# Loops over three samples: head aligned to a fetch block, closing branch hinted

## The chip, the cores and the metric

The kernel runs on one core of one Trainium2 chip. The metric is the time of one execution on the device in microseconds; the comparison uses the median of several runs.

## The reference

For each of 16 samples x[n] of 256 channels by 128 x 128 pixels in f32 (268 MB in all), with w1 of 256, a scalar b1, w2 of 256 x 256 and b2 of 256:

```python
xf = x.reshape(n, c, h * w)
logits = jnp.einsum('ncs,c->ns', xf, w1) + b1
attn = jax.nn.softmax(logits, axis=-1)
pooled = jnp.einsum('ncs,ns->nc', xf, attn)
ctx = jnp.einsum('oc,nc->no', w2, pooled) + b2
return x + ctx[:, :, None, None]
```

The softmax is over all 16384 pixels of a sample, so the context, and with it the first byte of the sample's output, is known only when the sample's last pixel has been read. Until then the sample stays on the chip.

## The kernel before, in words

A sample is cut into 16 chunks of 1024 pixels. A chunk has both halves of the channels, 128 partitions x 2 x 1024 values, 1 MB. The buffer xs has 24 slots of one chunk each: a whole sample and half of the next. Chunk k of sample n lies in slot (16 n + k) mod 24, so its load waits for the store of the chunk 24 places before it.

The order on each engine is written out by hand, with semaphores between them. Per chunk:
- SyncE (L116 to L161) waits for the store of the old chunk and issues the load of the new one (`loads_behind`, L130; `load`, L124).
- TensorE (`chunk_logits`, L181) multiplies the chunk with w1, negated and repeated over 128 columns, in four matmuls of 512 columns (L191), into one of three PSUM buffers. All 128 partitions then hold the same logits.
- VectorE (`chunk_min`, L286) adds b1 and takes the chunk's minimum of the negated logits (L290).
- ScalarE (`chunk_exp`, L229) takes the exponential against the chunk's own extreme, with its sum (L233).
- VectorE (`chunk_pool`, L293) multiplies both halves of the chunk with these exponentials and sums over the pixels, two instructions products (L297).

Per sample, between the last chunk and the first store: VectorE (`finish_pool`, L303) takes the extreme over the 16 chunks (neg_top, L305); ScalarE (`chunk_weights`, L237) makes the chunks' weights (L239); VectorE sums the pooled parts with them (L310, L314, L318); TensorE (`map_pooled`, L195) multiplies with w2, eight one-column matmuls as the hardware runs them (L202); VectorE adds b2 (context, L322). Then ScalarE adds the context to chunk after chunk of the sample, in two instructions (`add_context`, L242, line L245), and issues its store (`store`, L248, line L250), each followed by the exponentials of one chunk of the next sample (`body`, L253).

Each engine's program is sample 0, then a loop that runs five times over three samples each (`samples`, L108 to L113), then what is left of sample 15. In the body of VectorE (L332) the first work of a sample is the pooling of the last chunk of the sample before and `finish_pool`; in the body of ScalarE it is `chunk_weights`. In the body of TensorE (L206) the mapping of the sample before stands behind chunk 0. SyncE has a loop of its own (L151), four times over three samples. Each engine loops by itself, with no barrier; the three samples of an iteration make slots and buffers constant. A loop's closing branch and the change of its counter stand in the trace under the line of the Fori, L111.

Of the kernel before, what the change touches and what calls it, by code (L numbers as in the profile page):

```python
# [7 lines left out]
def context_block_kernel(nc: bass.Bass, x: bass.AP, w1: bass.AP, b1: bass.AP, w2: bass.AP, b2: bass.AP,  # L8
# [2 lines left out]
    ALU = mybir.AluOpType  # L11
    ACT = mybir.ActivationFunctionType
    AX = mybir.AxisListType

    P = 128
    SAMPLES, C, H, W = x.shape
# [7 lines left out]
    ROUND = 3  # L24
# [3 lines left out]
    LAST = SAMPLES - 1  # L28
# [6 lines left out]
    with ExitStack() as ctx:  # L35
# [63 lines left out]
        def slot(r, k):  # L99

            return (r * CHUNKS + k) % SLOTS

        def wait(eng, semaphore, value):

            if not isinstance(value, int) or value > 0:
                eng.wait_ge(semaphore, value)

        def samples(eng, body):  # L108

            body(0, 0)  # L110
            with eng.Fori(0, LAST // ROUND) as i:  # L111
                for j in range(ROUND):
                    body(i * ROUND + (1 + j), (1 + j) % ROUND)  # L113

        @block.sync
        def _(sp):  # L116

            def work_out(value):

                if not isinstance(value, int):  # L120
                    sp.compute_val(value)
                return value

            def load(n, r, k, loads_before):  # L124

                wait(sp, chunk_loaded[k], loads_before)
                sp.dma_start(xs[:, slot(r, k)],  # L127
                             x_v[:, bass.ds(n, 1), :, k * CHUNK:(k + 1) * CHUNK]).then_inc(chunk_loaded[k], DONE)

            def loads_behind(n, r, end=CHUNKS):  # L130

                for m in range(3):
                    work_out((n + m) * (C * H * W) * 4)
                dma_ends = [work_out((n + m) * DONE) for m in range(3)]
                for k in range(end):
                    sp.wait_ge(chunk_stored[k], dma_ends[1])
                    up, q = divmod(k + SLOTS, CHUNKS)
                    load(n + up, (r + up) % ROUND, q, dma_ends[up])

            with nc.allow_non_contiguous_dma(reason="256 weights and 128 times a bias"):  # L140
                sp.dma_start(w1_cols[:, :], w1.rearrange("(h p) -> p h", p=P)).then_inc(w1_loaded, DONE)
                sp.dma_start(neg_b1[:, :], b1.to_broadcast([P, 1])).then_inc(b1_loaded, DONE)

            sp.dma_start(xs[:, 0, :, 0:BANK], x_v[:, 0, :, 0:BANK]).then_inc(first_bank_loaded, DONE)
            sp.dma_start(xs[:, 0, :, BANK:CHUNK], x_v[:, 0, :, BANK:CHUNK]).then_inc(chunk_loaded[0], DONE)
            for c in range(1, SLOTS):
                if c == SLOTS - 1:
                    sp.wait_ge(w2_transposed, HALVES * HALVES)
                load(c // CHUNKS, c // CHUNKS, c % CHUNKS, c // CHUNKS * DONE)
            loads_behind(0, 0)  # L150
            with sp.Fori(0, LAST // ROUND - 1) as i:  # L151
                for j in range(ROUND):
                    loads_behind(i * ROUND + (1 + j), (1 + j) % ROUND)
            for n in range(LAST - ROUND + 1, LAST):
                loads_behind(n, n % ROUND, end=min(CHUNKS, TOTAL - SLOTS - n * CHUNKS))
            for k in range(CHUNKS):
                sp.wait_ge(chunk_added[k], SAMPLES * HALVES)
                sp.dma_start(out_v[:, LAST, :, k * CHUNK:(k + 1) * CHUNK],
                             xs[:, slot(LAST % ROUND, k)]).then_inc(chunk_stored[k], DONE)
            for k in range(CHUNKS):  # L160
                sp.wait_ge(chunk_stored[k], DONE * SAMPLES)  # L161
# [8 lines left out]
        @block.tensor  # L170
        def _(pe):
            def transpose_w2():

                pe.wait_ge(w2_loaded, DONE)
                pe.wait_ge(identity_made, 1)
                for ch in range(HALVES):
                    for oh in range(HALVES):
                        nc.tensor.transpose(transposed[:, ch, oh * P:(oh + 1) * P],
                                            w2_rows[:, oh, ch * P:(ch + 1) * P], identity).then_inc(w2_transposed, 1)

            def chunk_logits(n, r, k):  # L181
                if k > 0 or not isinstance(n, int):
                    pe.wait_ge(chunk_loaded[k], DONE * (n + 1))
                buf = (r * CHUNKS + k) % LOGIT_BUFS
                wait(pe, exp_ready, CHUNKS * n + k + 1 - LOGIT_BUFS)
                for b in range(CHUNK // BANK):
                    if k == 0 and isinstance(n, int):
                        pe.wait_ge(first_bank_loaded if b == 0 else chunk_loaded[0], DONE)
                    part = slice(b * BANK, (b + 1) * BANK)
                    for h in range(HALVES):  # L190
                        last = nc.tensor.matmul(logits[:, buf, part], neg_w1[:, h, :], xs[:, slot(r, k), h, part],  # L191
                                                start=(h == 0), stop=(h == HALVES - 1))
                last.then_inc(logits_ready, 1)

            def map_pooled(n, r):  # L195

                pe.wait_ge(w2_copied, 1)

                pe.wait_ge(pooled_ready, n + 1)
                for oh in range(HALVES):  # L200
                    for ch in range(HALVES):
                        last = nc.tensor.matmul(mapped[:, oh:oh + 1], w2T[:, ch, oh * P:(oh + 1) * P],  # L202
                                                pooled[:, r, ch:ch + 1], start=(ch == 0), stop=(ch == HALVES - 1))
                last.then_inc(mapped_ready, 1)

            def body(n, r):  # L206

                for k in range(CHUNKS):
                    chunk_logits(n, r, k)
                    if k == 0 and isinstance(n, int):  # L210
                        transpose_w2()
                    elif k == 0:
                        map_pooled(n - 1, (r - 1) % ROUND)

            pe.wait_ge(identity_made, 1)
            for _ in range(WARM_UPS):
                nc.tensor.matmul(mapped[:, 0:P], identity, identity, start=True, stop=True)  # L218
            pe.wait_ge(w1_spread, HALVES)
            samples(pe, body)  # L220
            map_pooled(LAST, LAST % ROUND)

        @block.scalar
        def _(act):
# [12 lines left out]
            def chunk_weights(n, r):  # L237
                act.wait_ge(top_ready, n + 1)
                nc.scalar.activation(weights[:, r, :], neg_max[:, r, :], ACT.Exp, bias=neg_top[:, r:r + 1],  # L239
                                     scale=-1.0).then_inc(weights_ready, 1)  # L240
# [12 lines left out]
            def body(n, r):  # L253
# [5 lines left out]
                for k in range(CHUNKS):  # L259
# [2 lines left out]
                        store(n - 1, before, k)  # L262
                    chunk_exp(n, r, k)

            samples(act, body)
            chunk_weights(LAST, LAST % ROUND)
            for k in range(CHUNKS):
                add_context(LAST, LAST % ROUND, k, halves=HALVES - 1)
# [2 lines left out]
        def _(dve):  # L271
# [21 lines left out]
            def chunk_pool(n, r, k):  # L293

                dve.wait_ge(exp_ready, CHUNKS * n + k + 1)
                for h in range(HALVES):
                    last = nc.vector.scalar_tensor_tensor(out=products[:, k % EXP_BUFS, h, :],  # L297
                                                          in0=xs[:, slot(r, k), h, :], scalar=1.0,
                                                          in1=exps[:, k % EXP_BUFS, :], op0=ALU.mult, op1=ALU.mult,
                                                          accum_out=pools[:, r, h, k:k + 1])  # L300
                last.then_inc(chunk_pooled, 1)

            def finish_pool(n, r):  # L303

                nc.vector.tensor_reduce(out=neg_top[:, r:r + 1], in_=neg_max[:, r, :], axis=AX.X,  # L305
                                        op=ALU.min).then_inc(top_ready, 1)
# [25 lines left out]
            def body(n, r):  # L332
# [7 lines left out]
                for k in range(CHUNKS):  # L340
# [3 lines left out]
                    if first and k == 1:  # L344
                        copy_w2T()

            samples(dve, body)
            chunk_pool(LAST, LAST % ROUND, CHUNKS - 1)
            finish_pool(LAST, LAST % ROUND)
            for k in range(CHUNKS):  # L350
# [26 lines left out]
```

## Time and profile before

| | us |
|---|---|
| median of 3 runs | 1329.37 |
| lowest and highest | 1328.8, 1329.53 |
| the profiled execution | 1328.4 |
| its span, first to last instruction | 1326.4 |

| engine | busy us | share of the span |
|---|---|---|
| TensorE, matmuls | 991.7 | 75% |
| TensorE, weight loads | 410.7 | 31% |
| VectorE | 939.5 | 71% |
| ScalarE | 831.1 | 63% |
| GpSimd | 0.7 | 0% |

### The profile page before, as it was taken

What the parts mean: (1) busy time and instruction counts of PE and PEld (TensorE: products, weight loads), DVE (VectorE), ACT (ScalarE), POOL (GpSimd) and SP (SyncE); (2) the same over time, 40 slices, a digit from 0 to 9 for tenths busy, and PEclk for the clock granted to TensorE, in tenths of its full rate; (3) what the DMA queues carried; (4) which work ended last, traced back from release to release, by engine and by line L of the source; (5) the groups of instructions that cost most, each with busy time, mean ns of one, the idle gap of its engine ahead of it and who ended that gap; (6) DMA issues with size and microseconds to landing.
All of it is one profiled execution on the core that took longest, in us unless ns stands there. A gap on an engine that the chain in (4) does not pass through costs nothing.

```text
span 1326.4 us, 9951 instructions
## 1 busy us (share of the span) xinstructions
PE 991.7 (75%) x2204; PEld 410.7 (31%) x2204; DVE 939.5 (71%) x1701; ACT 831.1 (63%) x1025; POOL 0.7 (0%) x6
## 2 busy tenths in 40 slices
PE   9988877778777787777777768786777777778730
PEld 4433323323232232322223223232323333323210
DVE  5979776777677776677777767677676667777770
ACT  2368665766667576575766647666576566766661
POOL 0000000000000000000000000000000000000000
PEclk9989899998999999899999999989999899999975
DMA  9969999999999999999999999999999999999979
GB/s 355 408 212 414 417 418 421 420 420 419 420 421 421 420 421 420 411 419 421 408 420 411 421 411 394 420 411 420 410 418 420 383 420 408 419 420 411 420 305 388
DMA packets 140555, 537.68 MB, mean 405 GB/s; under 512 B 8913, under 2 KB 9169, under 8 KB 140497
## 3 DMA queue, kind: packets, MB, share of 16 engines
q1 hardware_dynamic: 74672, 285.23, 53.6%
q10 hardware_dynamic: 65824, 251.94, 46.6%
q14 instruction: 55, 0.44, 0.1%
q8 instruction: 4, 0.07, 0.0%
HBM read 268.70 MB, written 268.44 MB: 405 GB/s over the span
## 4 chain that ended last, share of the span: by engine, by line
DMA 55%; ACT 18%; PE 9%; DVE 8%; issue 5%; ACTq 2%; SPq 0%; DVEq 0%
DMA out_dram<-xs 36%; DMA xs<-in_x_dram 19%; ACT xs L245 12%; PE logits L191 8%; ACT exps L233 6%; DVE products L297 6%; DVE logits L290 2%; ACTq L250 2%; PE mapped L202 1%; ACT weights L239 0%; DVE weighted L310 0%; ACTq L231 0%; DVE context L322 0%; SPq L127 0%; ACTq L35 0%
## 5 line engine op out<-in xcount | busy, mean ns | idle before, releaser
L191 PE MATMUL logits<-xs,neg_w 128*128 128x512 f32 x2048 | 966.2, 621 | 239.4 <-DMA xs<-in_x_dram 237.4
L191 PEld LDWEIGHTS logits<-xs,neg_w 128*128 128x128 f32 x2048 | 385.6, 196 | 807.1 <-issue 770.0
L297 DVE SCALAR_TENSOR_TENSOR products<-xs,exps 128x1024 f32<-128x1024 f32 x512 | 605.0, 1220 | 12.5 <-issue 8.9
L245 ACT ACTIVATE xs<-xs,context 128x1024 f32<-128x1024 f32 x496 | 538.9, 1136 | 36.4 <-DVE context L322 36.4
L290 DVE TENSOR_SCALAR_CACHE_REDUCE logits<-logits,neg_b 128x1024 f32<-128x1024 f32 x256 | 330.6, 1291 | 307.0 <-PE logits L191 307.0
L233 ACT ACTIVATE exps<-logits,neg_max 128x1024 f32<-128x1024 f32 x256 | 285.3, 1114 | 366.0 <-DVE logits L290 311.3
L202 PE MATMUL mapped<-pooled,w2T 128*128 128x1 f32 x128 | 21.9, 292 | 48.4 <-DVE weighted L310 48.4
L233 ACT ACTIVATION_READ_ACCUMULATOR exps<-logits,neg_max 128x1 f32 x256 | 49.3, 193 | 0.0
L239 ACT ACTIVATE weights<-neg_max,neg_top 128x16 f32<-128x16 f32 x16 | 4.9, 308 | 62.7 <-DVE neg_top L305 62.7
L297 DVE DVE_READ_ACCUMULATOR products<-xs,exps 128x1 f32 x512 | 42.1, 82 | 0.0
L202 PEld LDWEIGHTS mapped<-pooled,w2T 128*128 128x128 f32 x128 | 21.0, 249 | 61.2 <-issue 61.2
L290 DVE DVE_READ_ACCUMULATOR logits<-logits,neg_b 128x1 f32 x256 | 36.2, 141 | 0.0
L322 DVE SCALAR_TENSOR_TENSOR context<-mapped,inverse,b_cols 128x2 f32<-128x2 f32 x16 | 3.5, 219 | 21.2 <-PE mapped L202 21.2
L329 DVE TENSOR_SCALAR xs<-xs,context 128x1024 f32<-128x1024 f32 x16 | 10.7, 746 | 0.0
L310 DVE SCALAR_TENSOR_TENSOR weighted<-pools,weights 128x16 f32<-128x16 f32 x32 | 4.3, 173 | 7.4 <-ACT weights L239 7.4
L218 PE MATMUL mapped<-xs 128*128 128x128 f32 x24 | 5.2, 413 | 1.5 <-POOL xs L167 1.5
L218 PEld LDWEIGHTS mapped<-xs 128*128 128x128 f32 x24 | 5.0, 323 | 1.5 <-POOL xs L167 1.5
L318 DVE RECIPROCAL inverse<-total 128x1 f32<-128x1 f32 x16 | 2.6, 164 | 0.6
L314 DVE SCALAR_TENSOR_TENSOR weighted<-sums,weights 128x16 f32<-128x16 f32 x16 | 2.7, 170 | 0.0
L310 DVE DVE_READ_ACCUMULATOR weighted<-pools,weights 128x1 f32 x32 | 2.6, 82 | 0.0
L305 DVE TENSOR_REDUCE neg_top<-neg_max 128x1 f32<-128x16 f32 x16 | 2.6, 164 | 0.0
L233 ACT ACT_TABLE_LOAD x1 | 1.3, 1283 | 1.8 <-issue 1.8
(13 smaller groups left out, 4.9 us busy)
## 6 DMA issues: line engine op xcount, KB each, us to landing
xs<-in_x_dram SPq DMA_DIRECT2D x255, 1024.0 KB, 12.1
out_dram<-xs ACTq DMA_DIRECT2D x240, 1024.0 KB, 23.9
out_dram<-xs SPq DMA_DIRECT2D x16, 1024.0 KB, 14.8
xs<-in_x_dram SPq DMA_DIRECT2D x2, 512.0 KB, 6.2
xs<-in_L_conv_w_dram ACTq DMA_DIRECT2D x1, 256.0 KB, 3.3
w_cols<-in_L_conv_w_dram SPq DMA_DIRECT2D x1, 1.0 KB, 2.5
neg_b<-in_L_conv_b_dram SPq DMA_DIRECT2D x1, 0.5 KB, 3.2
b_cols<-in_L_conv_b_dram ACTq DMA_DIRECT2D x1, 1.0 KB, 2.9
```

Source lines behind the costliest of these rows:

```text
L191: last = nc.tensor.matmul(logits[:, buf, part], neg_w1[:, h, :], xs[:, slot(r, k), h, part], start=(h == 0), stop=(h == HALVES - 1))
L202: last = nc.tensor.matmul(mapped[:, oh:oh + 1], w2T[:, ch, oh * P:(oh + 1) * P], pooled[:, r, ch:ch + 1], start=(ch == 0), stop=(ch == HAL ...
L218: nc.tensor.matmul(mapped[:, 0:P], identity, identity, start=True, stop=True)
L233: nc.scalar.activation(exps[:, k % EXP_BUFS, :], logits[:, (r * CHUNKS + k) % LOGIT_BUFS, :], ACT.Exp, bias=neg_max[:, r, k:k + 1], scale= ...
L239: nc.scalar.activation(weights[:, r, :], neg_max[:, r, :], ACT.Exp, bias=neg_top[:, r:r + 1], scale=-1.0).then_inc(weights_ready, 1)
L245: nc.scalar.activation(xs[:, slot(r, k), h, :], xs[:, slot(r, k), h, :], ACT.Identity, bias=context[:, r, h:h + 1], scale=1.0).then_inc(ch ...
L250: act.dma_start(out_v[:, bass.ds(n, 1), :, k * CHUNK:(k + 1) * CHUNK], xs[:, slot(r, k)]).then_inc(chunk_stored[k], DONE)
L290: nc.vector.tensor_scalar(y, y, neg_b1[:, 0:1], None, ALU.add, ALU.min, accum_out=neg_max[:, r, k:k + 1]).then_inc(min_ready, 1)
L297: last = nc.vector.scalar_tensor_tensor(out=products[:, k % EXP_BUFS, h, :], in0=xs[:, slot(r, k), h, :], scalar=1.0, in1=exps[:, k % EXP_ ...
L310: last = nc.vector.scalar_tensor_tensor(out=weighted[:, h, :], in0=pools[:, r, h, :], scalar=1.0, in1=weights[:, r, :], op0=ALU.mult, op1= ...
L322: nc.vector.scalar_tensor_tensor(out=context[:, r, :], in0=mapped[:, 0:HALVES], scalar=inverse[:, r:r + 1], in1=b2_cols[:, :], op0=ALU.mul ...
L329: nc.vector.tensor_scalar(xs[:, slot(r, k), 1, :], xs[:, slot(r, k), 1, :], context[:, r, 1:2], None, ALU.add).then_inc(chunk_added[k], 1)
```

## The change

The loops on TensorE, VectorE, ScalarE and SyncE are opened by another call, with two options. [...] What the loops compute, their order, buffers and semaphores stay as they are.

```diff
--- before.py
+++ after.py
@@ -11,6 +11,7 @@
     ALU = mybir.AluOpType
     ACT = mybir.ActivationFunctionType
     AX = mybir.AxisListType
+    ENGINE = mybir.EngineType
 
     P = 128
     SAMPLES, C, H, W = x.shape
@@ -105,10 +106,10 @@
             if not isinstance(value, int) or value > 0:
                 eng.wait_ge(semaphore, value)
 
-        def samples(eng, body):
+        def samples(engine, body):
 
             body(0, 0)
-            with eng.Fori(0, LAST // ROUND) as i:
+            with nc.Fori(0, LAST // ROUND, engines=(engine,), hint_back_edge=True, head_slot={engine: 0}) as i:
                 for j in range(ROUND):
                     body(i * ROUND + (1 + j), (1 + j) % ROUND)
 
@@ -148,7 +149,8 @@
                     sp.wait_ge(w2_transposed, HALVES * HALVES)
                 load(c // CHUNKS, c // CHUNKS, c % CHUNKS, c // CHUNKS * DONE)
             loads_behind(0, 0)
-            with sp.Fori(0, LAST // ROUND - 1) as i:
+            with nc.Fori(0, LAST // ROUND - 1, engines=(ENGINE.SP,), hint_back_edge=True,
+                         head_slot={ENGINE.SP: 0}) as i:
                 for j in range(ROUND):
                     loads_behind(i * ROUND + (1 + j), (1 + j) % ROUND)
             for n in range(LAST - ROUND + 1, LAST):
@@ -217,7 +219,7 @@
             for _ in range(WARM_UPS):
                 nc.tensor.matmul(mapped[:, 0:P], identity, identity, start=True, stop=True)
             pe.wait_ge(w1_spread, HALVES)
-            samples(pe, body)
+            samples(ENGINE.PE, body)
             map_pooled(LAST, LAST % ROUND)
 
         @block.scalar
@@ -262,7 +264,7 @@
                         store(n - 1, before, k)
                     chunk_exp(n, r, k)
 
-            samples(act, body)
+            samples(ENGINE.Activation, body)
             chunk_weights(LAST, LAST % ROUND)
             for k in range(CHUNKS):
                 add_context(LAST, LAST % ROUND, k, halves=HALVES - 1)
@@ -344,7 +346,7 @@
                     if first and k == 1:
                         copy_w2T()
 
-            samples(dve, body)
+            samples(ENGINE.DVE, body)
             chunk_pool(LAST, LAST % ROUND, CHUNKS - 1)
             finish_pool(LAST, LAST % ROUND)
             for k in range(CHUNKS):
```

## Rows read from the trace of the kernel before

**Rows 1.** The page: moved GB/s in 40 slices, the instruction queue, loads to landing.
```profile
GB/s 355 408 212 414 417 418 421 420 420 419 420 421 421 420 421 420 411 419 421 408 420 411 421 411 394 420 411 420 410 418 420 383 420 408 419 420 411 420 305 388
...
q14 instruction: 55, 0.44, 0.1%
...
xs<-in_x_dram SPq DMA_DIRECT2D x255, 1024.0 KB, 12.1
```

**Rows 2.** Waits of VectorE, whole run: us in total, times, longest us.
```profile
DVE products L297 <- issue: 8.9, 4, 2.3
```

**Rows 3.** Chain of waits, 292 to 312 us: start us, us, what.
```profile
296.02 0.06 DVE logits L290
...
296.12 0.06 DVEq L111
...
299.61 2.02 issue
...
304.24 0.32 ACT weights L239
...
305.10 1.85 PE mapped L202 x8
...
309.64 0.38 ACTq L250
```

**Rows 4.** DMA, 299 to 302 us: packets, MB, share of 16 engines.
```profile
q14 instruction: 2, 0.02, 1.3%
```

**Rows 5.** Chain of waits, 374 to 392 us.
```profile
378.28 1.35 DVE logits L290 x2
...
384.28 0.32 ACT weights L239
...
385.14 1.04 PE mapped L202 x8
...
388.87 0.38 ACTq L250
```

**Rows 6.** Windows of 1 us: each engine's busy us, then granted clock, DMA share, GB/s.
```profile
305.00:306.00 1.00, 0.90 (x5) 0.93 (x5) 0.22 (x3) 0.00 (x0) 0.00 (x0) 0.50 1.01 397
385.00:386.00 1.00, 0.86 (x8) 0.89 (x8) 0.26 (x3) 0.00 (x0) 0.00 (x0) 1.00 1.00 410
```

**Rows 7.** Windows of 40 us behind six turns, columns as in rows 6.
```profile
548.00:588.00 40.00, 33.73 (x74) 14.59 (x75) 28.80 (x55) 29.03 (x36) 0.00 (x0) 0.91 1.02 411
628.00:668.00 40.00, 30.17 (x72) 12.42 (x72) 28.25 (x53) 28.43 (x35) 0.00 (x0) 1.00 1.02 410
...
792.00:832.00 40.00, 32.61 (x73) 14.36 (x74) 28.30 (x55) 28.61 (x36) 0.00 (x0) 0.92 1.01 391
872.00:912.00 40.00, 33.01 (x72) 14.33 (x72) 28.05 (x56) 28.73 (x35) 0.00 (x0) 0.91 1.02 413
...
1036.00:1076.00 40.00, 33.01 (x72) 14.34 (x72) 27.95 (x56) 28.73 (x35) 0.00 (x0) 0.91 1.01 390
1117.00:1157.00 40.00, 31.87 (x72) 13.07 (x72) 27.90 (x53) 28.48 (x35) 0.00 (x0) 0.96 1.02 409
```

**Rows 8.** Timeline of ScalarE: start us, us, instruction, idle before it and its releaser.
```profile
547.72 0.31 ACT L239 ACTIVATE weights<-neg_max,neg_top 128x16 f32<-128x16 f32 x1 [5.75 <-DVE neg_top L305]
...
791.81 0.31 ACT L239 ACTIVATE weights<-neg_max,neg_top 128x16 f32<-128x16 f32 x1 [5.74 <-DVE neg_top L305]
...
1036.18 0.31 ACT L239 ACTIVATE weights<-neg_max,neg_top 128x16 f32<-128x16 f32 x1 [5.69 <-DVE neg_top L305]
...
1278.42 0.31 ACT L239 ACTIVATE weights<-neg_max,neg_top 128x16 f32<-128x16 f32 x1 [3.40 <-DVE neg_top L305]
```

**Rows 9.** Chain of waits, 60 to 80 us; then a window of 10 us.
```profile
64.83 0.07 DVEq L111
...
69.09 2.38 DVE products L297 x5
...
67.00:77.00 10.00, 5.06 (x14) 3.04 (x13) 6.57 (x19) 3.67 (x5) 0.00 (x0) 0.71 0.02 9
```

## The prediction

> **What bounds the kernel now.** I read the page first. The row of transfer rates stands between 410 and 421 GB/s in most slices from the fourth on [rows 1]: x of 268 MB goes in and out once, and no compute engine is busy for more than the 75% of TensorE in the table above. Transfers bound the steady part; what is to be won lies where their rate falls. A change of instruction fetch can help only where an engine lacks instructions and a transfer waits for it.
>
> The waits of VectorE show such a place. Four times products L297 waited for "issue", which is nothing that the profile knows, 8.9 us in all, the longest 2.3 us [rows 2]. The loop over three samples runs five times, so it has four taken back edges, and each new iteration opens on VectorE with this very products instruction (chunk_pool of the last chunk of the sample before). The chain of waits puts the stop there: the loop's line, L111, at 296.12, the products queued before it until 299.61, and then 2.02 us of "issue" [rows 3]. From the loop's line to the next instruction of the new iteration that is 5.5 us, of which the queued products cover 3.4. The DMA view of 299 to 302 us has two packets of queue 14, the instruction queue [rows 4]; the whole run has 55 of them, 0.44 MB [rows 1], so 8 KB each. Nothing else in the stop could be fetched. I read it as a jump back to code that is no longer at hand.
>
> The stop sits at the one place in a sample where latency matters, which I call the turn: the last chunk's minimum, exps, pooling, softmax weights, mapping, context, first addition, first store. Compare the turn of 296 us, at a back edge [rows 3], with that of 378 us, inside an iteration [rows 5]. From the start of the last chunk's minimum to the weights: 304.24 - 296.02 = 8.22 us against 384.28 - 378.28 = 6.00, so 2.22 more. From the weights to the first store's issue: 309.64 - 304.24 = 5.40 against 388.87 - 384.28 = 4.59, so 0.81 more. [...] A back edge thus delays the first store by 3.03 us.
>
> **Does the DMA feel it?** Late stores mean late free slots and late loads. In the 40 us after a turn, the rate was 391 GB/s from 792 us and 390 from 1036 us, both at back edges, against 413 from 872 us and 409 from 1117 us; the early pair, 411 from 548 us (a back edge) and 410 from 628 us, shows no difference [rows 7]. (22 + 19) / 421 x 40 us = 3.9 us: **the lower bound**. It misses what the first two stops did by using up the stores that were still waiting in the queue. The upper bound is that all of the delay counts: 4 x 3.03 = 12.1 us.
>
> Between them stands the clock of whole cycles. The weights of four back-edge turns start at 304.24, 547.72, 791.81 and 1036.18, and those of the last turn, reached by falling out of the loop, at 1278.42 [rows 3, 8]. Three samples took 243.48, 244.09 and 244.37 us where the cycle ended in a back edge, mean 243.98, and 242.24 where it did not. The difference, 1.74 us a back edge, is my value, because it is measured end to end on the same stage and lies inside both bounds. 4 x 1.74 = **7.0 us**.
>
> **The change, part by part.** [...]
>
> *ScalarE*: it has the same loop, and the second packet of [rows 4] is presumably its own. It then waits for the weights' release anyway, so its refetch costs nothing today. With VectorE cured the weights would start near 302.0, and ScalarE must be ready by then. [...]
>
> *TensorE*: no stop at a back edge is visible beside the mapping's own wait; nothing to gain, and the cover if it had a stop is its wait for the load of the last chunk.
>
> *SyncE*: its loop has three back edges. A stop of 5.5 us would delay one load, while a load takes 12.1 us from issue to landing because others are ahead of it [rows 1]; I cost it at nothing either way.
>
> *The padding ahead of each loop*: every engine jumps over it once. On VectorE the entry is at 64.83, and queued products cover until 69.09 [rows 9], 4.26 us. If the target was not fetched, 5.5 us as at the back edge leaves 1.2 us bare, and in that stretch the DMA moves 9 GB/s [rows 9], so the whole of it would show. If the target is the next code in line, it costs nothing. I take 0 and keep 1.3 for the range.
>
> Sum: 1328.4 us of the profiled execution (span 1326.4 and 2.0 around it) - 7.0 = 1321.4. The median of the runs is 1329.37, 1.0 above the profiled one, so the forecast is **1322.4 us**; its own range is 1317.3 (all 12.1) to 1326.8 (3.9, and 1.3 for the entry).
>
> [...]
>
> **Rivals.** *Half a cure.* VectorE restarts at once, ScalarE does not: its branch comes behind the last exps, which start when the minimum ends, at 296.02 + 1.35 = 297.4 [rows 3, 5]; with VectorE's 5.5 us from there its weights come near 303.0 and not 302.0. Of 2.2 us a turn 1.2 are won, 7.0 x 1.2 / 2.2 = 3.8 us, so 1325.6. For it: a longer program on ScalarE (it also issues the stores). Against: it gets the same two remedies.
>
> [...]
>
> [...]
>
> **Chances.** Full cure 0.70, half a cure 0.10, still missing 0.13, slower 0.07. The measurement can tell about 0.2%, 2.7 us. The first two are faster: 0.80; the third is the same: 0.13; the last 0.07. The full cure alone is short of 8 in 10 once its own bounds are allowed for, so the range takes in no change: 1317.3 to 1329.6.
>
> **What would show it.** Right: VectorE's wait for issue at L297 gone or under 1 us in all; ScalarE's four longest waits for neg_top down from 5.7 us to the 3.4 of the last turn [rows 8]; the mapping near 1.0 us with the clock at 1.00 at the former back-edge turns; about 390 GB/s after 792 and 1036 us up at 410; cycles of three samples near 242. Wrong: the same four waits, or cycles still at 244 though the waits are gone, which would say that the stores in the queue had hidden them; a longer first turn, with the products behind the loop's entry starting later than 69.09 us; new waits for issue inside a body.

## The result

The changed kernel took 1314.29 us, the median of 4 runs (1313.68 to 1318.05), against 1329.45 for the kernel before in the same comparison. The ratio is 0.9887, with a 95% interval of 0.9862 to 0.9912: 15.2 us or 1.1% faster. The forecast was 1322.4, its range 1317.3 to 1329.6. The sign was right and the gain twice as large as forecast, also larger than the 12.1 us that I had called the most there was to win.

The page of the changed kernel, same slices as [rows 1]:

```profile
GB/s 353 409 214 415 414 419 420 420 421 421 421 420 421 421 421 421 421 421 421 421 421 421 421 421 421 421 421 421 421 421 421 421 421 421 421 421 421 421 304 389
...
q8 instruction: 5, 0.08, 0.0%
q14 instruction: 13, 0.11, 0.0%
```

From the ninth slice to the thirty-eighth the rate stands at 420 or 421 GB/s without a gap; the dips to 383, 394 and 411 of [rows 1] are gone, and so are 42 of the 55 packets of instructions. Between 222 and 1255 us the kernel before fetched 47 such packets on this queue, the changed one none. From the DMA view of the kernel before, 222 to 1255 us:

```profile
q14 instruction: 47, 0.39, 0.1%
```

The wait of products L297 for issue [rows 2] is gone too. The chain of waits, at the turn that answers to [rows 3]:

```profile
296.16 0.06 DVE logits L292
...
296.25 0.10 DVEq L112
...
296.56 0.04 DVEq L112
...
299.66 2.38 DVE products L299 x5
...
302.15 0.32 ACT weights L241
...
303.01 1.04 PE mapped L204 x8
...
306.74 0.39 ACTq L252
```

The loop's line appears at 296.25 and again at 296.56 on VectorE, now with no gap of two microseconds behind it. From the minimum to the weights 302.15 - 296.16 = 5.99 us, from there to the first store 4.59, the mapping took 1.04: within 0.01 us what [rows 5] had. So the 3.03 us of delay at a back edge went, as forecast. But the cycles of three samples tell another story. The timeline of ScalarE, as in [rows 8]:

```profile
302.15 0.31 ACT L241 ACTIVATE weights<-neg_max,neg_top 128x16 f32<-128x16 f32 x1 [3.40 <-DVE neg_top L307]
...
541.95 0.31 ACT L241 ACTIVATE weights<-neg_max,neg_top 128x16 f32<-128x16 f32 x1 [3.40 <-DVE neg_top L307]
...
781.96 0.31 ACT L241 ACTIVATE weights<-neg_max,neg_top 128x16 f32<-128x16 f32 x1 [3.40 <-DVE neg_top L307]
...
1021.86 0.31 ACT L241 ACTIVATE weights<-neg_max,neg_top 128x16 f32<-128x16 f32 x1 [3.40 <-DVE neg_top L307]
...
1261.72 0.31 ACT L241 ACTIVATE weights<-neg_max,neg_top 128x16 f32<-128x16 f32 x1 [3.40 <-DVE neg_top L307]
```

The cycles are 239.80, 240.01, 239.90 and 239.86 us. Those before were 243.48, 244.09, 244.37, and 242.24 for the one without a back edge at its end, which I had taken for undisturbed. It was not: it too lost 2.4 us. The windows of 40 us behind the turns, as in [rows 7], say the same:

```profile
542.00:582.00 40.00, 31.65 (x72) 13.04 (x72) 27.92 (x53) 28.68 (x35) 0.00 (x0) 0.96 1.02 421
622.00:662.00 40.00, 33.01 (x72) 14.29 (x72) 27.77 (x53) 28.72 (x35) 0.00 (x0) 0.91 1.02 421
782.00:822.00 40.00, 31.66 (x72) 13.28 (x72) 27.94 (x53) 28.70 (x35) 0.00 (x0) 0.96 1.02 421
862.00:902.00 40.00, 30.23 (x72) 12.39 (x72) 28.22 (x53) 28.69 (x35) 0.00 (x0) 1.00 1.03 421
1022.00:1062.00 40.00, 30.23 (x72) 12.39 (x72) 28.28 (x53) 28.60 (x35) 0.00 (x0) 1.00 1.02 421
```

421 GB/s each, where the turns without a back edge had 410, 413 and 409 [rows 7]. Something slowed the transfers at other turns too, not only where VectorE stopped.

At the loop's end the change has a price of its own. The chain of waits there:

```profile
1262.24 2.19 issue
...
1264.77 1.85 PE mapped L204 x8
...
1266.71 0.23 DVE context L324
```

Behind its last iteration VectorE stands for 2.19 us in mid-turn, and two packets of instructions come at 1263 and 1265 us. The last turn of the kernel before had no such stop. The mapping of 1.85 us is no part of the price: it took 1.85 us in the last turn before the change as well.

### The profile page after: what moved, and what is told of

It reads as the page before. It is cut to its first block, busy times and chain, and to the rows that moved or that the text cites. A ratio compares the mean times of both kernels' runs of the same rounds, so it can differ in the third digit from the quotient of the medians.

```text
span 1311.9 us, 9974 instructions
## 1 busy us (share of the span) xinstructions
PE 976.1 (74%) x2204; PEld 401.3 (31%) x2204; DVE 940.5 (72%) x1701; ACT 831.2 (63%) x1025; POOL 0.7 (0%) x6
## 4 chain that ended last, share of the span: by engine, by line
DMA 58%; ACT 17%; PE 8%; DVE 8%; issue 4%; ACTq 2%; SPq 0%; DVEq 0%
DMA out_dram<-xs 38%; DMA xs<-in_x_dram 20%; ACT xs L247 11%; PE logits L193 7%; ACT exps L235 6%; DVE products L299 5%; DVE logits L292 2%; ACTq L252 2%; PE mapped L204 1%; ACT weights L241 0%; DVE weighted L312 0%; ACTq L233 0%; DVE context L324 0%; SPq L128 0%; ACTq L36 0%
## 5 line engine op out<-in xcount | busy, mean ns | idle before, releaser
L193 PE MATMUL logits<-xs,neg_w 128*128 128x512 f32 x2048 | 953.5, 613 | 248.4 <-DMA xs<-in_x_dram 247.9
L193 PEld LDWEIGHTS logits<-xs,neg_w 128*128 128x128 f32 x2048 | 379.1, 193 | 809.8 <-issue 771.5
L331 DVE TENSOR_SCALAR xs<-xs,context 128x1024 f32<-128x1024 f32 x16 | 10.7, 746 | 0.0
## 6 DMA issues: line engine op xcount, KB each, us to landing
out_dram<-xs ACTq DMA_DIRECT2D x240, 1024.0 KB, 24.1
out_dram<-xs SPq DMA_DIRECT2D x16, 1024.0 KB, 13.9
```

What stands on the lines that cost most here:

```text
L331: nc.vector.tensor_scalar(xs[:, slot(r, k), 1, :], xs[:, slot(r, k), 1, :], context[:, r, 1:2], None, ALU.add).then_inc(chunk_added[k], 1)
```

## The experiments

Two theories. **A**, that of the prediction: VectorE's stop at the turn makes stores late, and late stores starve the DMA. All medians are of 4 to 10 runs beside runs of the kernel before on the same chip; "packets" are those of queue 14 between 222 and 1255 us, as the DMA view of that stretch counts them in each profile. The medians of the kernel before in these comparisons lie between 1329.44 and 1330.49 us, and the intervals are some 0.1 to 0.25% to each side: a difference of 1 or 2 us between two of the kernels below is not told by them alone.

| kernel | packets | median us | ratio to before (95%) |
|---|---|---|---|
| before | 47 | 1329.45 | 1 |
| changed | 0 | 1314.29 | 0.9887 (0.9862 to 0.9912) |
| VectorE's loop alone | 26 | 1328.16 | 0.9985 (0.9975 to 0.9994) |
| ScalarE's loop alone | 22 | 1329.52 | 0.9998 (0.9989 to 1.0008) |
| both of these | 1 | 1315.64 | 0.9900 (0.9884 to 0.9917) |
| hint alone, all loops | 0 | 1314.79 | 0.9883 (0.9867 to 0.9900) |
| alignment alone, all loops | 23 | 1321.25 | 0.9937 (0.9920 to 0.9953) |
| hint alone, two loops | 1 | 1313.43 | 0.9876 (0.9856 to 0.9897) |
| changed, stop of 2.4 us | 0 | 1312.28 | 0.9875 (0.9852 to 0.9898) |
| changed, stop of 7 us | 0 | 1312.69 | 0.9868 (0.9851 to 0.9885) |
| changed, GpSimd's code in 2 iterations | 5 | 1320.25 | 0.9922 (0.9903 to 0.9941) |
| the same in 5 | 26 | 1330.44 | 1.0006 (0.9997 to 1.0016) |
| the same in 15 | 84 | 1395.07 | 1.0481 (1.0457 to 1.0505) |
| in 5, with the stop of 7 us | 26 | 1327.62 | 0.9981 (0.9971 to 0.9991) |

### One engine's loop changed

```diff
-            with nc.Fori(0, LAST // ROUND, engines=(engine,), hint_back_edge=True, head_slot={engine: 0}) as i:
+            how = dict(hint_back_edge=True, head_slot={engine: 0}) if engine == ENGINE.DVE else {}
+            with nc.Fori(0, LAST // ROUND, engines=(engine,), **how) as i:
```

and SyncE's loop without either option. The second kernel has ENGINE.Activation in that place.

> Both options on VectorE's loop alone. Theory A (the stop of VectorE at the turn costs the time): VectorE's waits for issue go, ScalarE's own refetch may leave it up to 1 us late at four turns; 1314 to 1318 us. Theory B (each fetched 8 KB of instructions takes 0.31 us of one of the 16 DMA engines, and these engines fall behind the others): ScalarE's fetches, about half of the packets, stay; about 1322 us.

> Both options on ScalarE's loop alone. Theory A: ScalarE's refetch was hidden, VectorE's stop stays; 1328 to 1330 us. Theory B: half of the packets go; about 1322 us.

VectorE alone gave 1.7 us, ScalarE alone nothing: A's 1314 to 1318 failed, and so did B's 1322 for both, since half of the packets gone was not half of the gain. With VectorE cured, its wait for issue at the back edges is gone, and ScalarE's longest wait for neg_top is 4.1 us, against 5.7 before and 5.9 with ScalarE's loop alone changed:

```profile
ACT weights L241 <- DVE neg_top L307: 56.8, 16, 4.1
```

With ScalarE's loop alone changed, VectorE's stop is still there:

```profile
DVE products L299 <- issue: 8.5, 4, 2.4
```

The stop's disappearance, with the packets of ScalarE left, is thus worth 1.7 us in all (0.8 to 3.3 by the interval), not 7.

### A stop without a fetch

The changed kernel with STALL reductions ahead of neg_top, in one turn of each iteration:

```diff
+                if not isinstance(n, int) and r == 1:
+                    for i in range(STALL):
+                        nc.vector.tensor_reduce(out=idle[:, i:i + 1], in_=w2T[:, :, :], axis=AX.XY, op=ALU.max)
                 nc.vector.tensor_reduce(out=neg_top[:, r:r + 1], in_=neg_max[:, r, :], axis=AX.X,
```

> The changed kernel with four extra reductions of 128 x 512 on VectorE ahead of neg_top in one turn of each iteration, five turns in all, never at a back edge; no instruction is fetched again. Theory A: about 2.3 us later at five turns, and TensorE at the lower clock there; 15.2 / 4 = 3.8 us a turn, so about 1333 us. Theory B: 1314 to 1316 us.

> As the kernel with four extra reductions, now twelve, about 7 us at each of five turns, no code fetched again. Theory B: the stores still in the queue cover a gap between two stores of some 14 to 19 us on every DMA engine, as long as none is far behind; the gap here is 10.7 + 7 = 17.7 us, so little shows in the first half and a few us in the second: 1314 to 1325. Theory A: 5 x 7 = 35 us, 1349.

This fells A. With four reductions ScalarE's longest wait for neg_top was 5.8 us, as before the change; with twelve it was 10.5. The timeline of ScalarE in the latter, one turn:

```profile
376.20 0.38 ACTq L254 DMA_DIRECT2D out_dram<-xs  x1
...
389.50 0.31 ACT L243 ACTIVATE weights<-neg_max,neg_top 128x16 f32<-128x16 f32 x1 [10.52 <-DVE neg_top L312]
...
394.90 0.38 ACTq L254 DMA_DIRECT2D out_dram<-xs  x1
```

18.7 us pass between two issues of a store, against 13.4 to 13.8 at the back edges before, and the kernel is as fast as the changed one (1312.69 against 1314.29 us). The likely reason is that five stores are still in the queue when a turn begins (counted from the trace; a store took 23.9 us from issue to landing before), and two or three are left when the next one is issued.

That these two came out 2 us under the changed kernel lies within the intervals, but it fits the loop's end. Neither has the stop of 2.19 us in the last turn: 10.3 us pass there between two issues of a store, as in the kernel before, against 12.6 in the changed one, and by then no store is left in the queue to cover it. The six kernels with at most one packet between 222 and 1255 us sort by it: with a stop at the end 1314.29, 1314.79 and 1315.64 us, without one 1312.28, 1312.69 and 1313.43. Why some have it is open.

### Fetches without a stop

The changed kernel, and on GpSimd, which is idle, 600 instructions that do nothing:

```diff
+            with pool.Fori(0, LAST) as i:
+                pool.wait_ge(idle_set, i + 1)
+                pool.wait_ge(context_ready, i + 1)
+                nc.gpsimd.tensor_tensor(out=idle[:, 1:2], in0=idle[:, 0:1], in1=idle[:, 0:1],
+                                        op=ALU.add).then_inc(idle_set, 1)
+                for _ in range(600):
+                    nc.gpsimd.engine_nop()
```

The others loop 5 times, behind every third context, and 2 times.

> The changed kernel, and GpSimd runs a loop of 15 iterations over 600 instructions that do nothing, one iteration behind each context; its code is fetched again each time, some 75 to 90 packets of 8 KB more, and nothing waits for it. Theory A: 1314 to 1315 us. Theory B: 75 x 0.31 = 23 us of DMA engine time; if it all lies on one engine, up to 1337 us, and not under 1320.

> The changed kernel and GpSimd's idle code of 600 instructions, now in five iterations and not fifteen: 27 packets or so in place of 85, as many as ScalarE's alone, off every path of waits. Theory B: as with VectorE's or ScalarE's fetches alone, 1322 to 1330 us; by the 81 us that 85 packets cost, 81 x 27 / 85 = 26 us would be the most. A theory that needs an engine to wait for its code: 1314.

> GpSimd's idle code again, in two iterations, some 9 to 12 packets in place of the 26 that cost 16 us. If every packet costs alike: 4 to 7 us, 1319 to 1321. If the first ones only use up the lead that the queued stores give, and the cost begins when that is gone: 1314 to 1316.

At the turns no engine waits longer, VectorE and ScalarE have no wait for issue inside the loops, and yet the time goes up by 6, 16 and 81 us. What grows is the wait for data: with five iterations TensorE waits 258.9 us in all for loads, with fifteen 282.4, against 247.9 in the changed kernel. Waits of ScalarE, DMA from 222 to 1255 us and two windows behind turns, with five iterations:

```profile
ACT weights L252 <- DVE neg_top L318: 53.6, 16, 3.4
```

```profile
q14 instruction: 26, 0.21, 0.0%
```

```profile
626.00:666.00 40.00, 29.55 (x72) 12.08 (x71) 28.88 (x58) 26.77 (x34) 0.00 (x0) 1.00 1.02 397
```

```profile
868.00:908.00 40.00, 29.37 (x71) 12.21 (x71) 29.55 (x57) 25.82 (x34) 0.00 (x0) 1.00 1.01 394
```

The longest wait for neg_top is 3.4 us, as in the changed kernel, and the rate behind turns falls to 397 and 394 GB/s, as it did before the change. Counted over the whole run (46, 25 and 116 packets against 13), each further packet cost 16.1 / 33 = 0.49, 6.0 / 12 = 0.50 and 80.8 / 103 = 0.78 us. Two iterations put most of their packets ahead of 222 us and still cost 6 us, so no free allowance shows: my second reading, that the first packets only use up a lead, fell.

No kernel was run in which GpSimd does the same work without fetching its code again. Against its work as the cause: VectorE's products take 1.22 us each in all of them, ScalarE's additions 1.14, and ScalarE's or VectorE's own packets cost as much with GpSimd idle (1328.16 and 1329.52 us).

### The hint, the alignment, the two engines

```diff
-            with nc.Fori(0, LAST // ROUND, engines=(engine,), hint_back_edge=True, head_slot={engine: 0}) as i:
+            with nc.Fori(0, LAST // ROUND, engines=(engine,), hint_back_edge=True) as i:
```

is the kernel with the hint alone; SyncE's loop is changed alike. In the one with the alignment alone both calls have `hint_back_edge=False` and keep head_slot. In the third TensorE's and SyncE's loops have neither option, in the fourth `hint_back_edge=engine != ENGINE.PE`, SyncE's loop without options, and no head_slot anywhere.

> All four loops with the hint, none aligned. Theory B (a fetched packet of instructions sets one DMA engine back, and the time follows the engine that is set back most; a stop at the turn costs nothing): what matters is whether VectorE's and ScalarE's code still comes again in each iteration. If the hint only brings the head back earlier, their bodies still span more than is held, some 40 packets stay and the time is 1326 to 1329 us, with VectorE's waits for issue gone. If it ends the refetching, 1314. Theory A had 1314 in any case.

> All four loops aligned, none hinted. Theory B: VectorE's shorter body, which starts at the head of a block, stays on the chip, ScalarE's longer one does not and is fetched again; as in the kernel with VectorE alone changed, 1326 to 1329 us. If ScalarE's stays too, 1314, and then the hint does nothing here.

> Both options on VectorE and ScalarE, the loops of TensorE and SyncE as before. Alone each gave 2 us or nothing. Theory B: together they take all the packets away, and give the whole 15 us; and since TensorE's code behind its loop need not be fetched late (in the changed kernel its last mapping began 3 us after the weights, at other turns 0.9), 1312 to 1314 us. A theory by which each engine's fetches add up would have 1327.

> The hint alone, on VectorE and ScalarE alone; no alignment, TensorE and SyncE as before. Theory B: no refetch in the loops; the exit of TensorE's loop without the late fetch of 1265 us; 1312 to 1315. If the code of one of them comes again without alignment: over 1320.

In the traces the hint is one BRANCH_PREFETCH_HINT per iteration, at its head, on each engine whose loop has it (VectorE, ScalarE and TensorE 5 each, SyncE 4), 0.03 to 0.07 us long. With the alignment VectorE, ScalarE and TensorE have 6 branches at the loop's line and not 5, SyncE 5 and not 4; the one more stands at the entry.

With the hint alone (no head_slot) no code is fetched in the loops (0 packets, 1314.79 us); B's fear of 40 packets was wrong, its 1314 right. With alignment alone (hint_back_edge=False) 23 packets came. I take them for ScalarE's code and VectorE's for code that stays: VectorE has no wait for issue left, and the five packets of an iteration come like ScalarE's in the kernel with VectorE's loop alone changed, the last ones some 70 us apart:

```profile
q14 instruction: 23, 0.19, 0.0%
```

It gave 8.2 of the 15 us. The two loops that mattered are VectorE's and ScalarE's: 1315.64 with both options on them. The hint alone on these two gave 1313.43, within the spread of the changed kernel; its median lies 1 us lower, which this comparison cannot tell from none (it has no stop in the last turn).

### Load on one DMA engine that is no code

SyncE issues a small load behind every second chunk of the changed kernel:

```diff
+                sp.dma_start(spare[p:p + 1, :], x_v[0:1, 0, 0, 0:BANK]).then_inc(spare_loaded[p], DONE)
```

> The changed kernel, and SyncE issues a load of one row of 2 KB behind every second chunk, 117 in all, into a buffer that nobody reads. If such a row is one packet on always the same DMA engine, it is 117 x 0.1 = 12 us of that engine, more than the instructions of ScalarE or VectorE take (24 x 0.31 = 7.4 us). Theory B in its wide form (any load put on one engine alone sets it back): over 1318. If only fetches of instructions do it, or if the row is spread over the engines: 1314 to 1317.

> As the kernel with 117 small loads, but each now waits only for the one of the same place a sample ago, so SyncE no longer stands waiting for them (689 us of waits before, which spoiled the comparison). 116 loads of one row of 2 KB, 0.084 us a packet, 9.7 us in all. Theory B in its wide form (load put on one DMA engine alone, whatever it carries): 1318 to 1328. Only fetches of instructions do it, or the row goes to changing engines: 1314 to 1316.

The first of the two took 1325.47 us but tells little by itself: SyncE stood 689 us in front of these loads and issued the others late. In the second these waits are gone but for one at the end. Its DMA issues, then SyncE's waits:

```profile
spare<-in_x_dram SPq DMA_DIRECT2D x116, 2.0 KB
```

```profile
SPq L130 <- DMA out_dram<-xs: 997.7, 230, 26.7
...
SPq L168 <- DMA spare<-in_x_dram: 12.6, 1, 12.6
```

116 packets of 2 KB, 0.084 us each, 9.7 us together, made the kernel 11.3 us slower than the changed one (1325.56, ratio to before 0.9966, 0.9954 to 0.9978). That the row goes over one engine I read from its semaphore: it moves twice per load, once at the issue (114.2 us) and once when the data is there (126.07), where a chunk's moves 16 times. On that reading the 11.3 us bear out the wide form of B, for data as well. One reservation: these loads stand in the queue of the big ones, whose landing went from 12.0 to 15.9 us. Most of that is the last share. Of the chunk loads issued between 1000 and 1100 us, worked out from the traces, the 15th share landed 11.8 us from issue and the last 16.8, against 9.0 and 12.0 in the changed kernel: again one share lies far behind the other fifteen.

### The stop and the fetches together

The code of GpSimd in five iterations and the twelve reductions, both as above, in one kernel.

> The two additions together: GpSimd's idle code in five iterations (alone 1330.4 us, 16 more than the changed kernel) and the twelve reductions at five turns (alone 1312.7, nothing lost). If the two are independent: 1329 to 1331. If late stores are covered by what is queued on each DMA engine, and the fetches have used that cover up on most engines, the 7 to 8 us at each of five turns now show in part: 1338 to 1365.

Neither reading was right about the size: the two together take 1327.62, 3 us under the fetches alone, and the intervals of the two do not meet. The loop's end accounts for most of that: the last two stores are issued 10.3 us apart here, 12.6 with the fetches alone. ScalarE waited up to 10.5 us for neg_top, and nothing was added:

```profile
ACT weights L254 <- DVE neg_top L323: 89.1, 16, 10.5
```

So late stores cost nothing here either, with GpSimd's 26 packets in the loops. By B that is because the one engine that is behind still has work queued and sets the pace; the run does not show it. Of the stores of sample 13, worked out from the trace, the 15th share landed 16.0 us from issue here and the last 19.0 (medians), against 14.7 and 24.1 with the fetches alone.

### The shares of a store

Each store of a chunk raises its semaphore 16 times. From these times, the medians over a sample's 16 stores, us from issue, worked out from the trace:

```
                              sample 2               sample 7               sample 13
                          first  15th  last      first  15th  last      first  15th  last
before                     19.9  23.8  24.0        9.3  22.1  24.1        9.7  17.8  23.8
changed                    19.8  23.5  24.1       17.5  22.2  24.1       14.4  19.6  24.1
VectorE's loop alone       18.8  24.2  24.6       12.0  20.5  24.4       10.9  14.0  24.6
ScalarE's loop alone       19.5  24.2  25.8       12.1  15.8  25.4       11.9  15.2  25.4
GpSimd's code in 5         18.2  22.8  24.5       10.4  19.2  24.0       10.0  14.7  24.1
```

In sample 2 the shares lie within 4.1 to 6.3 us of each other. Wherever one engine alone fetches code, 15 shares are done by 14 or 15 us in the end, and the last one comes at 24 or 25. I read that as one DMA engine about two chunks behind the rest, by 10 us and a chunk every 5.0 (240 / 48). Once the others finish their part 10 to 12 us after issue, they should run dry in the 10.7 us without a store at each turn. There the rate does fall: in the stretch 12 to 16 us behind the last store ahead of a turn, the mean over the seven turns between 700 and 1200 us is 352 GB/s before the change and 353 with GpSimd's code in five iterations, against 421 in the changed kernel and 420 in the one with the stop of 7 us. So I read the dips of [rows 7] as engines that are ahead and stand idle; stores that come 2.4 or 7 us later do not make them.

## Why the prediction was off

**What bounds the kernel**: right that transfers do, at 421 GB/s, and that only their dips were to be won. Wrong was the last sentence of its first paragraph, that a change of instruction fetch can help only where an engine lacks instructions and a transfer waits for it. GpSimd's packets cost 6 to 81 us with no such wait.

**The stop of VectorE is a jump to code no longer at hand, and the change ends it**: right. The issue at four back edges is gone (8.9 us in all), the turn that was compared is 3.04 us shorter, its mapping is at 1.04 us, with the granted clock at 1.00 there (303 to 304 us) against 0.50 in [rows 6]. By what means the options do it no run shows; with them no packet of instructions came between 222 and 1255 us.

**"Does the DMA feel it?"**: this step failed. I took the lost rate behind the back edges for the effect of late stores and priced them at 1.74 us each. The runs with a stop and no fetch show that late stores cost nothing, up to 7 us at five turns; with VectorE's stop alone cured 1.7 us were won, and not 7.0. What cost the time was the packets themselves, which I had counted (55, 8 KB each) and used only as proof of the stop. The sum has no term for them. The right sign was in part luck: the same two options end both the stop and the packets. The price of 1.74 rested on the last cycle, 242.24 us, as the undisturbed one, and the upper bound on the stops as the only loss; both were below the truth, since an undisturbed cycle takes 239.9. [rows 7] had the warning: 410, 413 and 409 GB/s behind turns without any stop, against 421 elsewhere in [rows 1]. I compared the turns with each other and not with 421. Had I asked for all that was missing up to 421, I would have found (10 + 11 + 30 + 8 + 31 + 12) / 421 x 40 = 9.7 us in these six windows alone.

**ScalarE's refetch "costs nothing today"**: wrong for the same reason, and the term put at nothing. The one wait that goes with it is ScalarE's own: issue ahead of one exps behind a turn's first store, 1.0 to 1.1 us, five times, before the change and with VectorE's loop alone changed. It is gone with ScalarE's loop alone changed, and that won nothing (1329.52 us). With ScalarE's 26 packets left 13.9 us of the 15.2 were still lost (the kernel with VectorE's loop alone changed).

**The hint, the entry, SyncE, TensorE**: the hints, 0.03 to 0.06 us each in the changed kernel, cost nothing that shows in the loops. At the entry, with its one branch more, the products behind it started at 69.05 us, as before at 69.09; the 1.3 us kept for the range were not needed. I had not thought of the loop's end, where 2.19 us of issue appeared and nothing covered them.

**Stops and fetches apart.** The stop of 2.02 us of issue at a back edge came with two packets [rows 3, 4] and went wherever VectorE's loop was changed. The fetches need no stop: with the hint left out and the alignment kept, 23 packets came, neither VectorE nor ScalarE waited for issue inside the loops, and the time was 1321.25 us against 1314.29. For this kernel, bound by its transfers, each packet added on GpSimd cost 0.5 to 0.8 us.

**The rivals**: half a cure, a miss that stays and a slower kernel did not come. The case that came, a gain beyond my upper bound, had no place in the sum.

## What to carry to other kernels

When transfers bound a kernel, compare every stretch with the highest rate of the page, not only with its neighbours, and count what shares the DMA engines with the data: instructions that come again and again, and loads of a single row. Work that I take to go over one DMA engine cost its own time or more here, even where no engine waited for it (0.49 to 0.78 us for a packet of instructions of 0.31, 0.097 for a row of 0.084), and curing one of two engines that caused it gave almost nothing (1.7 us for VectorE, nothing for ScalarE, of 15.2). A delay in front of a store cost nothing while stores were queued (7 us at five turns, 1312.69 us), and seems to have cost its full length, 2.19 us, at the last turn, where none were: test it with a stop of that length before you price it.

## What was not expected of the hardware

A packet of 8 KB of instructions is on its DMA engine for 0.31 us, yet cost 0.49 to 0.78 us of the whole; the small loads, 0.084 us each, cost 0.097. VectorE's and ScalarE's fetches most likely lie on different DMA engines: with 22 or 26 packets from one engine the kernel takes 1328 to 1330 us, with 47 from the two together 1329, with 84 from GpSimd alone 1395. By that it is not their number in all that counts, but the number from the engine that has most. Where the rest of the time of a fetch goes, and why alignment alone lost 7 us with 23 packets when VectorE's loop alone lost 13.9 with 26, stays open; which engine carries which queue was not seen. In the changed kernel the last share still drifts away from the first, from 4.3 us in sample 2 to 9.7 in sample 13, with no fetch at all; it had not begun to cost anything when the kernel ended.
